# Block sums of the FFN weights by accumulating DMAs, with four token buffers and rearranged last norms

## What was changed

Of a unit's three sums each is now made by a pair of DMAs: one loads and casts the first addend, a second loads the other and accumulates onto it. GpSimd keeps the two differences. A unit's sums are stored while the next unit is under way. `PREP` places the first 18 units two duos later in chunk 0 and up to duo 16 of chunk 2, and of the last 18 one in chunk 4 instead of five. In the FFN four token buffers take the place of two, their reloads come two quads earlier and the turns one quad earlier. Of the last chunk's norms, VectorE takes the two steps that scale by the mean and deviation, which GpSimd had.

```diff
-PREP = {(0, m): 1 for m in (8, 10, 12, 14)}
+PREP = {(0, m): 1 for m in (10, 13)}
 PREP.update({(1, m): 1 for m in range(0, 32, 3)})
-PREP.update({(2, m): 1 for m in (2, 8, 14)})
+PREP.update({(2, m): 1 for m in range(0, 20, 4)})
 PREP_EARLY = len(PREP)
-PREP.update({(4, m): 1 for m in (1, 4, 7, 10, 13)})
+PREP.update({(4, 14): 1})
 PREP.update({(5, m): 1 for m in range(0, 32, 3)})
-PREP.update({(6, m): 1 for m in (2, 8)})
+PREP.update({(6, m): 1 for m in range(0, 24, 4)})
...
-TURN_DVE = {12: (0, 1), 13: (2, 3, 4, 5), 14: (6, 7)}
+TURN_DVE = {11: (0, 1), 12: (2, 3, 4), 13: (5, 6, 7)}
...
             def fetch(u):
...
-                    g_.wait_ge(d_po[u % 2], 48 * (u // 2))
-                if u >= PREP_EARLY:
+                    g_.wait_ge(d_po[u % 2], 32 * (u // 2))
+                    g_.wait_ge(d_pq[u % 2], 16 * (u // 2))
+                if u == PREP_EARLY:
                     g_.wait_ge(S.av, first_step(4))
                 src = dwf[u // 12]
+                four, three = pieces(u)
                 for k in range(0, 4, 2):
-                    to = pieces(u)[0]
                     lo = first_of(u, k)
-                    g_.dma_start(to[:, lo:lo + 2, :].rearrange("p a b -> p (a b)"),
+                    g_.dma_start(four[:, lo:lo + 2, :].rearrange("p a b -> p (a b)"),
                                  src[u % 12, :, 512 * k:512 * k + 1024]).then_inc(d_pi[u % 2], 16)
+                g_.dma_start(three[:, 0, :], src[u % 12, :, 0:512]).then_inc(d_pi[u % 2], 16)
+                g_.dma_start(three[:, 1:3, :].rearrange("p a b -> p (a b)"),
+                             src[u % 12, :, 0:1024]).then_inc(d_pi[u % 2], 16)
 
             def combine(u):
-                g_.wait_ge(d_pi[u % 2], 32 * (u // 2 + 1))
+                src = dwf[u // 12]
                 three = pieces(u)[1]
-                for k in range(2):
-                    g_.tensor_tensor(three[:, 1 + k, :], quarter(u, k), quarter(u, 2 + k),
-                                     ALU.add).then_inc(S.pre, 1)
-                g_.tensor_tensor(three[:, 0, :], quarter(u, 0), quarter(u, 1), ALU.add).then_inc(S.pre, 1)
-                g_.wait_ge(S.pre, 5 * u + 3)
+                g_.wait_ge(d_pi[u % 2], 64 * (u // 2 + 1))
+                g_.dma_start(three[:, 0, :], src[u % 12, :, 512:1024], accum_op=ALU.add).then_inc(d_pa[u % 2], 16)
+                g_.dma_start(three[:, 1:3, :].rearrange("p a b -> p (a b)"), src[u % 12, :, 1024:2048],
+                             accum_op=ALU.add).then_inc(d_pa[u % 2], 16)
                 g_.tensor_tensor(quarter(u, 2), quarter(u, 2), quarter(u, 1), ALU.subtract).then_inc(S.pre, 1)
                 g_.tensor_tensor(quarter(u, 3), quarter(u, 3), quarter(u, 0), ALU.subtract).then_inc(S.pre, 1)
...
+            def put_three(u):
+                to = dcw[u, :, :].rearrange("p (a b) -> p a b", a=7)
+                g_.wait_ge(d_pa[u % 2], 32 * (u // 2 + 1))
+                g_.dma_start(to[:, 4:7, :], pieces(u)[1]).then_inc(d_pq[u % 2], 16)
...
                         u = next(units)
                         if u == PREP_EARLY:
                             fetch(u)
+                        if u not in (0, PREP_EARLY):
+                            put_three(u - 1)
                         combine(u)
-                        put(u)
-                        if u + 1 < UNITS and u + 1 != PREP_EARLY:
+                        put_four(u)
+                        if u + 1 in (PREP_EARLY, UNITS):
+                            put_three(u)
+                        else:
                             fetch(u + 1)
...
             def last_norm(i):
...
-                g_.tensor_scalar(y[:], y[:], mv[:, 0:1], r3, ALU.subtract, ALU.mult).then_inc(S.xbp, 1)
...
-                g_.tensor_scalar(quarters(z2b[:]), plain(x[:]), mv_2[:, 0:1], r2, ALU.subtract,
-                                 ALU.mult).then_inc(S.z2d, 1)
...
                 if p % 2 and p + 1 < NPHASE:
                     c = p // 2 + 1
-                    if j == 8:
-                        load_zi(8 * c)
-                        load_zi(8 * c + 1)
+                    if 6 <= j < 10:
+                        if c == 1 and j == 8:
+                            y.wait_ge(S.d_x1p, 32)
+                            y.wait_ge(S.z2d, 30)
+                        load_zi(8 * c + j - 6)
                     elif j == 11:
-                        for k in range(6):
+                        for k in range(4):
                             y.wait_ge(S.tev, 16 * c + 2 * (k + 1))
-                            load_zi(8 * c + 2 + k)
+                            load_zi(8 * c + 4 + k)
```

More of the change, by code:

```diff
@@ L105 @@
 TAIL = {0: "b0 b1 b2", 1: "b3 b4 b5", 2: "b6 b7", 3: "w0 w1", 5: "w2 w3", 7: "w4 w5", 9: "w6 w7"}
-TAIL_DVE = {0: "b0 b1 b2", 1: "b3 b4 b5", 2: "b6 b7", 3: "w0 w1", 5: "w2 w3", 6: "s0", 7: "w4 w5", 8: "s1",
-            9: "w6 w7", 10: "s2", 12: "s3"}
-TAIL_ACT = {4: "f0", 6: "f1", 7: "g0", 8: "f2", 9: "g1", 10: "f3", 11: "g2", 13: "g3"}
+TAIL_DVE = {0: "b0 b1 b2", 1: "b3 b4 b5", 2: "b6 b7", 3: "w0 w1", 4: "n0", 5: "w2 w3 s0", 6: "n1 z0",
+            7: "w4 w5 s1", 8: "n2 z1", 9: "w6 w7 s2", 10: "n3 z2", 12: "s3", 13: "z3"}
+TAIL_ACT = {3: "f0", 5: "f1 g0", 7: "f2 g1", 9: "f3 g2", 12: "g3"}
 TAIL_END = 12
 TURN_ORDER = (0, 4, 1, 5, 2, 6, 3, 7)
-TURN_DVE = {12: (0, 1), 13: (2, 3, 4, 5), 14: (6, 7)}
-PREP = {(0, m): 1 for m in (8, 10, 12, 14)}
+TURN_DVE = {11: (0, 1), 12: (2, 3, 4), 13: (5, 6, 7)}
+PREP = {(0, m): 1 for m in (10, 13)}
 PREP.update({(1, m): 1 for m in range(0, 32, 3)})
-PREP.update({(2, m): 1 for m in (2, 8, 14)})
+PREP.update({(2, m): 1 for m in range(0, 20, 4)})
 PREP_EARLY = len(PREP)
-PREP.update({(4, m): 1 for m in (1, 4, 7, 10, 13)})
+PREP.update({(4, 14): 1})
 PREP.update({(5, m): 1 for m in range(0, 32, 3)})
-PREP.update({(6, m): 1 for m in (2, 8)})
+PREP.update({(6, m): 1 for m in range(0, 24, 4)})
 UNITS = 36
@@ L127 @@
 RIGHT = {1: 4, 2: 0, 3: 2, 4: 3, 5: 1, 6: 5, 7: 6}
-SEMS = """d_cf d_gb d_cb d_ce d_xin d_xr0 d_xr1 d_xr2 d_x1s0 d_x1s1 d_x1s2 d_z2s d_wo d_zi0 d_zi1 d_pi0 d_pi1
+SEMS = """d_cf d_gb d_cb d_ce d_xin d_xr0 d_xr1 d_xr2 d_x1s0 d_x1s1 d_x1s2 d_z2s d_wo d_zi0 d_zi1 d_zi2 d_zi3 d_pi0 d_pi1
 d_po0 d_po1 d_x1p d_z2p d_xrp d_ol pre ex sc av mk anc sfo sln inv fmm fed fea sqa sqd bnd st1
-rln r1 zd st3 r3 xb xbv xbp vs vx st2 r2 z2d ztd tev zs dum m5 m4 c12
+rln r1 zd st3 r3 xb xbv xbp yn vs vx st2 r2 z2d ztd tev zs dum m5 m4 c12
 c21 m1 c11 c22 tc sc2 sda vd sdb silu hm hs oadd""".split()
@@ L388, in build_program @@
     yb1 = at("yb1", [128, D], F32, 204800)
-    zi = [at("zi%d" % i, [128, D], BF16, 172032 + 2048 * i) for i in range(2)]
+    zi = [at("zi%d" % i, [128, D], BF16, (172032, 174080, 192512, 194560)[i]) for i in range(4)]
     mask = cb[:, 0:128]
@@ L472, in build_program @@
         d_x1s = [S.d_x1s0, S.d_x1s1, S.d_x1s2]
-        d_zi = [S.d_zi0, S.d_zi1]
+        d_zi = [S.d_zi0, S.d_zi1, S.d_zi2, S.d_zi3]
         d_pi = [S.d_pi0, S.d_pi1]
         d_po = [S.d_po0, S.d_po1]
+        d_pq = [ent(nc.semaphore("d_pq%d" % i)) for i in range(2)]
+        d_pa = [ent(nc.semaphore("d_pa%d" % i)) for i in range(2)]
         d_r = [ent(nc.semaphore("d_r%d" % i)) for i in range(4)]
@@ L482, in build_program @@
         with nc.Block() as blk0:
-            every = list(S) + d_w + d_x0 + d_zs + d_zr + d_r + d_dw + d_xf + d_o
+            every = list(S) + d_w + d_x0 + d_zs + d_zr + d_r + d_dw + d_xf + d_o + d_pq + d_pa
             @blk0.vector
@@ L521, in prepared @@
         def prepared(eng):
-            eng.wait_ge(d_po[0], 48 * ((PREP_EARLY + 1) // 2))
-            eng.wait_ge(d_po[1], 48 * (PREP_EARLY // 2))
+            eng.wait_ge(d_po[0], 32 * ((PREP_EARLY + 1) // 2))
+            eng.wait_ge(d_pq[0], 16 * ((PREP_EARLY + 1) // 2))
+            eng.wait_ge(d_po[1], 32 * (PREP_EARLY // 2))
+            eng.wait_ge(d_pq[1], 16 * (PREP_EARLY // 2))
         def prepared_all(eng):
-            eng.wait_ge(d_po[0], 48 * (UNITS // 2))
-            eng.wait_ge(d_po[1], 48 * (UNITS // 2))
+            eng.wait_ge(d_po[0], 32 * (UNITS // 2))
+            eng.wait_ge(d_pq[0], 16 * (UNITS // 2))
+            eng.wait_ge(d_po[1], 32 * (UNITS // 2))
+            eng.wait_ge(d_pq[1], 16 * (UNITS // 2))
         @block.tensor
@@ L850, in turn_z2 @@
                         v.wait_ge(S.c22, 2 * PER * (c - 1) + PER + 12)
-                v.wait_ge(d_zi[i % 2], n("zi%d" % (i % 2), 64))
+                z = i % 4 if c else i % 2
+                v.wait_ge(d_zi[z], n("zi%d" % z, 64))
                 half, j = divmod(TURN_ORDER[i], 4)
@@ L855, in turn_z2 @@
                     v.transpose(to.rearrange("p c (a j) -> p a c j", a=4),
-                                blocks_of(zi[i % 2][:])[:, :, 4 * hd:4 * hd + 4, :]).then_inc(S.tev, 1)
+                                blocks_of(zi[z][:])[:, :, 4 * hd:4 * hd + 4, :]).then_inc(S.tev, 1)
             def evac(g, kind, i):
@@ L966, in ln2_z @@
                 v.wait_ge(S.r2, t + 1)
-                if t > 0:
```

(68 more changed lines are left out.)

## The program it belongs to

```python
x = x + attn(layernorm(x))        # x: (16, 2048, 1024) f32, 16 heads of 64, causal
x = x + ffn(layernorm(x))
# attn(z): y = z + softmax(q k^T / 8) v @ Wo ; layernorm(y, eps=1e-3) * gamma + beta
# ffn(z):  h = silu(z @ wg.T / 127) * (z @ wu.T / 127) ; h @ wd.T / 127
# wg, wu: (3072, 1024) int32, wd: (1024, 3072) int32, values -127..127
```

## Where the time went without the edit

| | |
|---|---|
| median of three runs | 2140.99 us |
| profiled execution | 2130.22 us, span of its slowest core 2128.7 us (cores 2086.0 to 2128.7) |
| busy, share of the span | PE 85%, DVE 60%, ACT 47%, GpSimd 25% |
| chain that ended last | PE 57%, DMA 14%, GpSimd 10%, issue 7%, DVE 6% |
| DMA queues, share of 16 engines | hardware queue 30.4%, GpSimd's software queue 18.4% |
| window 340 to 424 us | PE busy 7.68 us of 84 |
| window 900 to 930 us | PE busy 0 us of 30 |

### Profiler output for the unedited kernel

The page is one execution under the profiler, slowest core; times in us unless marked ns, Lnnn a source line. Parts: engine busy times, 40 slices in busy tenths (PEclk is TensorE's granted clock), DMA queues, the critical chain, the costliest instruction groups (busy, mean ns, idle before and its releaser), DMA issues.

```text
span 2128.7 us, 50502 instructions; the slowest of 8 cores (2086.0 to 2128.7 us)
## 1 busy us (share of the span) xinstructions
PE 1819.3 (85%) x17826; PEld 772.7 (36%) x17826; DVE 1283.5 (60%) x2166; ACT 995.2 (47%) x1457; POOL 528.9 (25%) x566
## 2 busy tenths in 40 slices
PE   5888893199997989749977969989998899979999
PEld 2433331033333333213322424434443344434443
DVE  3668863165778796445465745656566565656565
ACT  2466683188854677538965423313231222313231
POOL 2245545400034454520031471050003200050000
PEclk9999997599999999869988989999999999989999
DMA  9565744330445756332042554649174753549162
GB/s 169 103 187 138 202 108 117 87 111 22 130 123 129 195 143 183 97 90 76 7 145 86 197 173 163 213 137 311 52 253 129 245 196 132 190 145 310 45 242 80
DMA packets 109138, 311.99 MB, mean 147 GB/s; under 512 B 12896, under 2 KB 41824, under 8 KB 108896
## 3 DMA queue, kind: packets, MB, share of 16 engines
q1 hardware_dynamic: 75456, 213.49, 30.4%
q0 software_dynamic: 33440, 95.27, 18.4%
HBM read 253.49 MB, written 81.26 MB: 157 GB/s over the span
## 4 chain that ended last, share of the span: by engine, by line
PE 57%; DMA 14%; POOL 10%; issue 7%; DVE 6%; ACT 4%; SPq 1%; DVEq 0%; ACTq 0%; POOLq 0%
PE s L727 18%; PE p L727 18%; PE p L554 11%; DMA kb<-wg 5%; PE s L637 4%; ACT pb L1239 3%; PE p L657 3%; POOL vb L1347 3%; DMA kb<-wu 2%; DMA fw<-cw 2%; DVE small L808 1%; PE p L670 1%; POOL vb L1349 1%; POOL kb L1352 1%; DMA kb<-wd 1%
## 5 line engine op out<-in xcount | busy, mean ns | idle before, releaser
L1239 ACT ACTIVATE pb<-s,small 128x1024 bf16<-128x1024 f32 (+3 forms) x640 | 595.0, 985 | 290.8 <-PE s L637 287.7
L727 PE MATMUL p<-z,fw 128*128 128x512 bf16 x1288 | 299.6, 386 | 28.6 <-POOL z L1376 16.9
L727 PE MATMUL s<-z,fw 128*128 128x512 bf16 x1400 | 314.8, 381 | 7.9 <-ACT tt L1250 4.5
L657 PE MATMUL p<-pb,vb 128*32 128x512 bf16 (+3 forms) x2560 | 195.6, 358 | 78.7 <-DVE pb L1037 74.3
L637 PE MATMUL s<-qb,kb 64*128 64x512 bf16 (+3 forms) x1280 | 204.4, 358 | 21.7 <-ACT pb L1239 16.9
L554 PE MATMUL p<-wo_s,an 128*32 128x512 bf16 x2048 | 139.1, 391 | 80.0 <-DVE kb L870 76.0
L727 PEld LDWEIGHTS s<-z,fw 128*128 128x128 bf16 x1400 | 136.7, 98 | 176.7 <-issue 16.0
L727 PEld LDWEIGHTS p<-z,fw 128*128 128x128 bf16 x1288 | 126.9, 99 | 187.9 <-issue 42.7
L1370 POOL TENSOR_TENSOR z<-z 128x512 bf16<-128x512 bf16 x16 | 18.5, 1157 | 682.3 <-DVE z L855 682.3
L727 PE MATMUL s<-dw,hb 128*128 128x512 bf16 x672 | 160.2, 396 | 25.0 <-DVE s L1068 25.0
L1347 POOL TENSOR_TENSOR vb<-kb 128x512 bf16<-128x512 bf16 x72 | 88.8, 1249 | 301.6 <-DMA kb<-wg 91.9
(11 more groups left out here) (111 smaller groups left out, 2443.6 us busy)
## 6 DMA issues: line engine op xcount, KB each, us to landing
fw<-cw SPq DMA_DIRECT2D x96, 896.0 KB, 6.5
dw<-cw SPq DMA_DIRECT2D x48, 896.0 KB, 8.8
cw<-kb POOLq DMA_DIRECT2D x72, 256.0 KB, 3.0
xr<-x SPq DMA_DIRECT2D x34, 512.0 KB, 5.0
xt<-x POOLq DMA_DIRECT2D x32, 512.0 KB, 11.3
xin<-x SPq DMA_DIRECT2D x29, 512.0 KB, 5.1
x<-xr SPq DMA_DIRECT2D x28, 512.0 KB, 3.0
cw<-vb POOLq DMA_DIRECT2D x36, 384.0 KB, 4.7
```

The source lines that it names most:

```text
L657: pe.matmul(p4[r, off:off + w], vb[:, ve, hc:hc + 32], pb[t % NPB][:, j // 2, 0:w], start=(tau == 0), stop=end, tile_position=(0, 32 * j), ...
L727: last = pe.matmul(out, left, right, start=(opens and x == 0), stop=(x == hi - 1), skip_group_check=True)
L1239: a.activation(pb[step % NPB][:, :, 0:w], spair[step % 2][:, :, 0:w], ACT.Exp, bias=bias[g % 2][:, pr:pr + 1], scale=0.125).then_inc(S.ex, 1)
```

## On the chip

Change in run time: +3.2%.

The kernel after takes 2209.68 us (median of four runs, from 2206.83) against 2145.39 us before: ratio 1.0317, 95% interval 1.0245 to 1.039. The profiled execution took 2206.83 us, its slowest core 2205.3 us. The ratios here leave out the runs that a second, slower state of the chip disturbed, while medians and upper ends still hold them; compare by the ratios.

A forecast was written before the change was run, and what follows sets the result against it. The prediction took TensorE's two waits for GpSimd's weight units, so the time per unit, as the bound. Its terms -30 + 17 - 22 = -35 us gave 2105 us, 8 times in 10 between 2045 and 2165.

The forecast's parts named there:

- first stall: TensorE's 76.0 us wait at the first barrier of 18 weight units in attention; these units end about 30 us earlier: -30 us.
- second stall: TensorE's 38.9 us wait behind the last 18 weight units in attention; their later start gives about 17 us more.
- FFN part: Earlier token turns remove most of three 5.6 us waits for token sums, last norms a few us: together 22 us.
- What bounds the kernel: TensorE stands still twice in the attention half for weight units GpSimd prepares, 76.0 and 38.9 us; time per unit counts.
- Price of the DMAs: About 1.7 us of the DMA engines per 256 KB casting load; casting per unit rises from 3.4 to 8.5 us.
- From that price to the time of a unit: GpSimd's weight units: from 17.1 us alone and about 18 beside attention traffic to 14.5 and 16 us.
- About 56 us later: Delay of the last 18 units: one late in chunk 4, seventeen after it, instead of beginning with chunk 4.
- 2 us per unit: Time each of the last 18 units was to win back against their later start, 34 us in all.
- The strongest way to slower: Accumulates and larger loads fill the DMA queue, a unit stays at 18 us: about 2172 us; slower by over 2%: 0.15.
- +50: Growth of the wait behind the last 18 units, in us, if a unit stays at 18 us.

## Looking back

### Why the prediction was wrong

The forecast was 2105 us, within 2045 to 2165, from a sum of -30 us (first stall) + 17 (second stall) - 22 (FFN part). Measured: 2209.68 us, outside the range and on the other side. The two stalls are the waits for the first 18 and for the last 18 of the 36 weight units that GpSimd prepares.

**The main cause.** Two parts of the change each cost more than the third gains. With the FFN part alone (four token buffers, earlier turns and the rearranged last norms, units as before) the kernel ran at 0.9765 of the time before, 50 us less (0.0235 x 2134.66). On top of that, units made with accumulating DMAs at the old places cost 83 us (1.0152), the new places with five sums on GpSimd 74 us (1.0111), and both together 118 us (1.0317). The new way of making a unit raises the DMA engines' work for it from 7.2 to 12.7 us, 2.5 us of that by the two accumulating DMAs and the rest by the loads. So beside other traffic a unit gets longer instead of shorter: at the same places the wait from its first load to the next unit grew from 9.0 to 13.9 us, while GpSimd's own part fell only from 8.6 to 5.9 us, and the unit went from 17.4 to 19.8 us. The new places put the start of the last 18 units about 77 us later, as if a unit had become much shorter. Both end in the same wait: VectorE stands until GpSimd is through with its units, 133.8 us in the mean instead of 39.7.

**What bounds the kernel: right.** The two stalls were named, and their change carries the result: 19.5 and 94.1 us longer in the mean of eight cores. With the estimated 20 us of work that TensorE lost between 90 and 340 us, and about 50 us gained in the FFN, that comes to 84 us; the mean span of the eight cores in the same two profiles grew by 86 us (2106.5 to 2192.8).

**Price of the DMAs: right.** The prediction took 1.7 us of all DMA engines for each 256 KB of casting load, and so 5.1 us more per unit. Where nothing but units runs, the DMA engines were busy for 12.7 us per unit instead of 7.2, 5.5 more. Leaving the two accumulating DMAs out saved 2.5 us; their share in the estimate was 2.6. The Trainium skill, "DMA: Bandwidth & Descriptors", section "Bandwidth", gives 341 GB/s for a load of 1 MB issued by GpSimd. The trace comes within about a tenth of that, with smaller loads: those at the start of this kernel read twice the 6.39 MB that they land, in 41.7 us (69.5% of 60 us), so an estimated 306 GB/s.

**From that price to the time of a unit: the step that failed.** "I estimate 14.5 us alone and 16 us beside other traffic." Measured were 16.04 us alone (16.2 in the mean of 24 such units), and 19.8 us at the old places, 18.3 at the new ones, where part of the units run while everything else stands. The start was off as well: the 17.1 us read for a unit alone before the change was a long one, the mean was 15.8, so alone nothing was gained at all. The 18 us beside other traffic stood in none of the rows it named, but fits the trace (17.8 us on the slowest core over the last 18).

The 14.5 us took the accumulates as hidden. They are not: with the two accumulating DMAs left out a unit alone is 14.43 us. Alone, they cost the 1.6 us on GpSimd and not in the wait for the load: GpSimd needs 1.13 us to issue them, its subtractions take 0.7 us longer beside them, and the time from the next load to the next unit is nearly the same with and without them (10.3 and 10.5 us). Beside attention, which wants the DMA engines too, 12.7 us of DMA work per unit brings them to a share of 0.89, and there the wait for the load is what grows, by 4.9 us at the old places; the 1.5 us allowed for other traffic was far too little for that.

**Slower token loads: left out.** With the DMA share at 0.89 instead of 0.62 or 0.63, what is not a unit slows too. At the same old places VectorE's waits for loads of x, the tokens, rise from 16.7 to 42.0 us when the sums come by DMA, and TensorE is busy for 10 and 20 us less in two stretches of 250 and 245 us. The stalls grow by only 32 of the 83 us that the accumulating DMAs cost there. The sum had no term for this.

**The first stall: -30 forecast, +19.5 measured.** It rests on the unit, and falls with it: the 18th unit began 38 us later than before (436.3 us instead of 397.9, mean of eight cores), where the end of these units had been forecast about 30 us earlier. About half of the 19.5 us cannot be put down to the units: with the FFN part alone this stall was already 10 us longer than before (82.6 against 72.3), and why stays open.

**The second stall: +17 forecast, +94.1 measured.** The sign was right. "About 56 us later" was too small for the new start: GpSimd's idle time ahead of the first of these loads went from 39.4 to 116.8 us, 77 more. And nothing was won back: 2 us per unit had been counted on, and a unit lost 0.9.

**The FFN part: -22 forecast, -50 measured.** The mechanism was right and the size too small, because at each turn of the tokens only the wait of 5.6 us for their sums was counted, and a few us for the last norms. In the 60 us around a turn TensorE stood for 11 us, and its mean granted clock was 0.89 to 0.94 of full speed; now it stands for 2 us at 1.00. That is about 60 matmuls more per turn, at 0.216 us each (57.97 us for 268) 13 us, so 39 us for the three turns. The rest is ahead of the first turn at least in part, where the last norms lie: between the second stall and that turn, TensorE's waits in the FFN for VectorE and ScalarE fell from about 21 to 10 us on the slowest core with the FFN part alone.

**The other side.** The strongest way to slower that was named is the one that came about: the DMA queue fills, and a unit stays at 18 us. Its time, 2172 us (its terms of +50 and -22 give 2169), was too low by the later start and the slower token loads.

### What to carry to other kernels

Moving sums from an engine to accumulating DMAs pays only if the DMA engines have room: work out their share with the new transfers, beside everything else that runs then, and not only for the pipeline that is changed. Here GpSimd, which was idle for about half of a unit, gave up 2.7 us per unit up to its next load, and the wait behind that load grew by 4.9. Issuing the DMAs costs the engine too: 1.1 us of the 3.4 us saved went to the issue of the two accumulating ones. And place work by the pace that was measured: a place that is cut for a faster unit costs its full delay when the unit is not faster.

### What the runs showed that was not expected

Two costs that end in the same wait did not add up: 74 and 83 us alone, 118 together. The gap of 39 us is more than the intervals of the four ratios explain (together an estimated 28 us), though not by much. A likely reason, which no run isolates: at the new places the last units run in part while the other engines stand, where they take less time (18.3 instead of 19.8 us) and delay nobody's loads. What also stays open is how much of the longer wait for a load comes from the larger loads themselves and how much from the stores and accumulates that share the DMA engines with them; leaving the accumulates out took about 1.1 us off that wait over the last 18 units.
